# Converting the weights through SBUF and ScalarE instead of in the GpSimd DMAs, in a recurrent-attention and mixture-of-experts layer on 8 cores

## The chip, the cores and the metric

The kernel runs on the 8 cores of one Trainium2 chip. Each core gets 4 of the 32 sequences and its own copy of all weights, and the cores do not talk to each other. The metric is the device time in microseconds of the slowest core. Lower is better.

## What is computed

One layer on x of shape (32, 2048, 1024): a layer norm, a linear recurrence with decay over 16 heads, a mixture of 32 experts (6 chosen for each token) plus a shared expert, and a gated residual.

```python
xn = layernorm(x)
q, k, v = split(xn @ W_qkv.T)            # W_qkv (3072, 1024); k is layer-normed per head
S_t = gamma * S_{t-1} + v_t k_t^T ; y_t = S_t q_t
s = y @ W_o.T                            # W_o (1024, 1024)
h = relu(xn @ up_w[e].T) ** 2            # up_w (32, 512, 1024)
moe = sum_e combine[:, e] * (h_e @ down_w[e].T)      # down_w (32, 1024, 512)
shared = relu(xn @ shared_up.T) ** 2 @ shared_down.T # (2048, 1024), (1024, 2048)
out = x + s * silu(moe + shared)
```

All weights come as f32. The matmuls of the kernel take bf16.

## The kernel before

`build` records instructions with `r.op(engine, fn, waits, inc)` into one list for each engine; `flush` writes each list out in the order of recording. An engine works strictly in that order: an instruction that waits holds up all that is behind it on the same engine, and a DMA is issued only when its turn comes on the engine that issues it. SP (`"sync"`) issues the loads, the stores and the transposing DMAs, GpSimd (`"gpsimd"`) the converting and accumulating DMAs.

The order of the work is this.

- **Weights to bf16 (L158 to L169).** `cast_dma` issues from GpSimd one DMA for each weight tensor or expert. Source is f32 in HBM, destination a bf16 scratch tensor in HBM (`wqkv_bf`, `wo_bf`, `gate_bf`, `up_bf`, `down_bf`, `shup_bf`, `shdown_bf`), so the DMA itself converts. They count on `ldw0`, `ldw0b` (the projections) and `ldw1` (all that the experts use). There are 70 of them, for 167.8 MB of f32 read and 83.9 MB of bf16 written. None waits for anything.
- **Copy of x to the output (L170 to L173).** Four DMAs of 8.4 MB each from GpSimd, behind the casts, copy x into `out` (counter `pf`); the end of the kernel adds the layer's result onto it.
- **Decay tables (L185 to L270).** SP loads small constants, and ScalarE, VectorE and one small matmul make `b_full`, `DT_all`, `a_sm` and others from them.
- **Attention.** 16 steps of 512 tokens. For the first one, `emit_ln(0)` loads x in four tiles of 128 tokens (L327), ScalarE and VectorE normalise them (L331 to L357), SP stores them to `xn_scratch` (L370) and reads them back transposed with 8 DMAs (L376). After that SP issues 8 transposing DMAs for `wqkvT` (L391, which wait for `ldw0` and `ldw0b`) and 8 for `woT` (L398). The first projection matmul (L420) waits for all of these (`WT`). In each step the layer norm of the next is interleaved.
- **Experts.** 8 groups of 1024 tokens; for each group the 4 slices of the shared expert and then the 32 experts. Their weights are read transposed from the bf16 scratch tensors by SP (L740, L745, L752), which wait for all of `ldw1`. This part starts only after attention has ended (`barrier`).
- **End (L1043).** SP waits for the last accumulating stores.

Of the kernel before, what the change touches and what calls it, by code (L numbers as in the profile page):

```python
# [6 lines left out]
BF16 = mybir.dt.bfloat16  # L7
AF = mybir.ActivationFunctionType
# [78 lines left out]
def build(n_batches=4, debug=False, do_attn=True, do_ffn=True,  # L87
# [14 lines left out]
    shup_w = nc.dram_tensor("shup_w", [SI, D], F32, kind="ExternalInput").ap()  # L102
    shdown_w = nc.dram_tensor("shdown_w", [D, SI], F32, kind="ExternalInput").ap()
# [6 lines left out]
    out = nc.dram_tensor("out", [n_batches, L, D], F32, kind="ExternalOutput").ap()  # L110
# [6 lines left out]
    shup_bf = nc.dram_tensor("shup_bf", [SI, D], BF16, kind="Internal").ap()  # L117
    shdown_bf = nc.dram_tensor("shdown_bf", [D, SI], BF16, kind="Internal").ap()
# [5 lines left out]
    with ostack:  # L124
# [6 lines left out]
        sb, psb = mk_alloc(ostack)  # L131
        mksem = lambda name: ostack.enter_context(nc.semaphore(name))

        r = Rec()
        ct = Ctr(mksem("ct"))
        cv = Ctr(mksem("cv"))
        cs = Ctr(mksem("cs"))
        r_cg = Ctr(mksem("cg"))
        ldw0 = Ctr(mksem("ldw0"), 16)
        ldw0b = Ctr(mksem("ldw0b"), 16)  # L140
        ldw1 = Ctr(mksem("ldw1"), 16)
        lcst = Ctr(mksem("lcst"), 16)
        lwT = Ctr(mksem("lwT"), 16)
        lxA = [Ctr(mksem("lxA0"), 16), Ctr(mksem("lxA1"), 16)]
        lxnT = [Ctr(mksem("lxnT0"), 16), Ctr(mksem("lxnT1"), 16)]
        sxn = Ctr(mksem("sxn"), 16)
        ss = Ctr(mksem("ss"), 16)
        lgT = Ctr(mksem("lgT"), 16)
        lxg = [Ctr(mksem("lxg0"), 16), Ctr(mksem("lxg1"), 16)]
        lwe = [Ctr(mksem("lwe0"), 16), Ctr(mksem("lwe1"), 16)]  # L150
        lxl = [Ctr(mksem("lxl0"), 16), Ctr(mksem("lxl1"), 16)]
        lsl = [Ctr(mksem("lsl0"), 16), Ctr(mksem("lsl1"), 16)]
        sto = [Ctr(mksem("sto0"), 16), Ctr(mksem("sto1"), 16)]

        ones_row = sb("ones_row", [1, 128])
        lgb = sb("lgb", [128, H])

        def cast_dma(dst, src, ctr):  # L158
            return r.op("gpsimd", lambda e, d=dst, s=src: e.dma_start(out=d, in_=s),
                        inc=ctr, selfsync=False)  # L160
        cast_dma(wqkv_bf[:, 0:512], w_qkv[:, 0:512], ldw0)
        cast_dma(wqkv_bf[:, 512:1024], w_qkv[:, 512:1024], ldw0b)
        cast_dma(wo_bf, w_o, ldw0)
        cast_dma(gate_bf, gate_w, ldw1)
        for e_ in range(NE):
            cast_dma(up_bf[e_], up_w[e_], ldw1)
            cast_dma(down_bf[e_], down_w[e_], ldw1)
        cast_dma(shup_bf, shup_w, ldw1)
        cast_dma(shdown_bf, shdown_w, ldw1)  # L169
        pf = Ctr(mksem("pf"), 16)  # L170
        for b_ in range(n_batches):
            r.op("gpsimd", lambda e, b_=b_: e.dma_start(out=out[b_], in_=x_in[b_]),
                 inc=pf, selfsync=False)  # L173
# [23 lines left out]
        for n in dstm:  # L197
            r.op("sync", lambda e, d=dstm[n], s=cst[n]: e.dma_start(out=d[:], in_=s),
                 inc=lcst, selfsync=False)
        r.op("sync", lambda e: e.dma_start(out=lgrow[:], in_=log_gamma),  # L200
             inc=lcst, selfsync=False)
        CST = lambda: (lcst, lcst.n)

        v_ones = r.op("vector", lambda e: e.memset(ones_row[:], 1.0), inc=cv)
        s1 = r.op("scalar", lambda e: e.activation(out=lgtmp[:], in_=lgrow[:], func=AF.Exp,
# [3 lines left out]
                  waits=[(cs, s1)], inc=cv)  # L209
# [4 lines left out]
                  waits=[(cs, s2)], inc=cv)  # L214
        with nc.psum_tensor("lg_ps", [128, 512], F32) as lg_ps_t:
# [3 lines left out]
                      waits=[(cv, v2), (cv, v_ones)], inc=ct)  # L219
            v_lgb = r.op("vector", lambda e: e.tensor_copy(out=lgb[:], in_=lg_ps[:, 0:H]),  # L220
                         waits=[(ct, t1)], inc=cv)
        v4 = r.op("vector", lambda e: e.tensor_scalar(
            out=btmp[:].rearrange("p (h d) -> p h d", d=DK),
            in0=lgb[:].unsqueeze(2).broadcast_to([128, H, DK]),
            scalar1=revcol_sb[:, 0:1], scalar2=None, op0=ALU.mult),
            waits=[(cv, v_lgb), CST()], inc=cv)
        r.op("scalar", lambda e: e.activation(out=b_full[:], in_=btmp[:], func=AF.Exp),
             waits=[(cv, v4)], inc=cs)
        v5 = r.op("vector", lambda e: e.tensor_scalar(out=gcs[:], in0=lgb[:], scalar1=float(C),
                                                      scalar2=None, op0=ALU.mult),  # L230
                  waits=[(cv, v_lgb)], inc=cv)
        sgc = r.op("scalar", lambda e: e.activation(out=gcs[:], in_=gcs[:], func=AF.Exp),
                   waits=[(cv, v5)], inc=cs)
        r.op("vector", lambda e: e.memset(gI_z[:], 0.0), inc=cv)
        for pb in range(2):
            r.op("vector", lambda e, pb=pb: e.tensor_tensor(
                out=gI_z[pb * 64:(pb + 1) * 64, :]
# [6 lines left out]
                waits=[(cs, sgc), CST()], inc=cv)  # L244
            r.op("vector", lambda e, pb=pb: e.tensor_copy(
                out=lgQ[pb * 64:(pb + 1) * 64, :],
                in_=lgb[pb * 64:(pb + 1) * 64, pb:H:2]),
                waits=[(cv, v_lgb)], inc=cv)
        v_lgq = cv.n
        vd1 = r.op("vector", lambda e: e.tensor_tensor(  # L250
            out=DT_all[:].rearrange("p (h t) -> p h t", t=C),
            in0=deltaT_sb[:].unsqueeze(1).broadcast_to([128, H, C]),
            in1=lgb[:].unsqueeze(2).broadcast_to([128, H, C]), op=ALU.mult),
            waits=[(cv, v_lgb), CST()], inc=cv)
        sd1 = r.op("scalar", lambda e: e.activation(out=DT_all[:], in_=DT_all[:], func=AF.Exp),
                   waits=[(cv, vd1)], inc=cs)
        r.op("vector", lambda e: e.tensor_tensor(
            out=DT_all[:].rearrange("p (h t) -> p h t", t=C),
            in0=DT_all[:].rearrange("p (h t) -> p h t", t=C),
            in1=causalT_sb[:].unsqueeze(1).broadcast_to([128, H, C]), op=ALU.mult),  # L260
            waits=[(cs, sd1), CST()], inc=cv)
        va = r.op("vector", lambda e: e.tensor_tensor(
            out=atmp[:].rearrange("p (f t) -> p f t", t=C),
            in0=tmod1_sb[:].unsqueeze(1).broadcast_to([128, 8, C]),
            in1=lgQ[:].unsqueeze(2).broadcast_to([128, 8, C]), op=ALU.mult),
            waits=[(cv, v_lgq), CST()], inc=cv)
        r.op("scalar", lambda e: e.activation(out=a_sm[:], in_=atmp[:], func=AF.Exp),
             waits=[(cv, va)], inc=cs)
        decay_s = cs.n
        decay_v = cv.n  # L270
        pstack.close()

        with astack:
            wqkvT = sbA("wqkvT", [128, 8 * 3 * D], BF16)
            woT = sbA("woT", [128, 8 * D], BF16)
            if do_attn:
# [112 lines left out]
                for dc in range(8):  # L389
                    wc = (ldw0, ldw0.n) if dc < 4 else (ldw0b, ldw0b.n)  # L390
                    r.op("sync", lambda e, dc=dc: e.dma_start(  # L391
                        out=wqkvT[:, dc * 3 * D:(dc + 1) * 3 * D],
                        in_=wqkv_bf[:, dc * 128:(dc + 1) * 128], transpose=True),
                        waits=[wc] +
                              ([(cv, decay_v), (cs, decay_s)] if dc == 0 else []),
                        inc=lwT, selfsync=False)
                for dc in range(8):
                    r.op("sync", lambda e, dc=dc: e.dma_start(  # L398
                        out=woT[:, dc * D:(dc + 1) * D],
                        in_=wo_bf[:, dc * 128:(dc + 1) * 128], transpose=True),  # L400
                        waits=[(ldw0, ldw0.n)], inc=lwT, selfsync=False)
                WT = (lwT, lwT.n)

                for isc in range(NSC):
# [3 lines left out]
                    if sc == 0:  # L408
                        last_state_v = r.op("vector", lambda e: e.memset(S_z[:], 0.0),
                                            waits=[(ct, last_Y_t)], inc=cv)  # L410
# [5 lines left out]
                    for fc in range(8):  # L416
                        pp = fc % 2
                        w0 = [ld_xnT, WT, (cv, v_lgb)] + ev_qkv[pp]
                        for dc in range(8):
# [5 lines left out]
                                waits=(w0 if dc == 0 else []),  # L425
                                inc=(ct if dc == 7 else None), selfsync=False)
                        ev_q[fc] = r.op("scalar", lambda e, fc=fc, pp=pp: e.activation(  # L427
                            out=QT[:, fc * SC:(fc + 1) * SC], in_=qkv_ps[pp][:], func=AF.Copy),
                            waits=[(ct, tq)], inc=cs)
                        ev_qkv[pp] = [(cs, ev_q[fc])]  # L430
                    v_qa = r.op("vector", lambda e: e.tensor_tensor(  # L431
                        out=Qa[:].rearrange("p (f c t) -> p f c t", c=4, t=C),
# [3 lines left out]
                        waits=[(cs, ev_q[7]), (cs, decay_s)], inc=cv)  # L436
                    ev_v_tc = [0] * 4
                    v_kln_tc = [0] * 4
                    for tc in range(4):
                        for nch in range(4):  # L440
                            pp = nch % 2
                            w0 = list(ev_qkv[pp])
                            for dc in range(8):
# [7 lines left out]
                                    waits=(w0 if dc == 0 else []),  # L451
                                    inc=(ct if dc == 7 else None), selfsync=False)
                            if nch < 2:
                                ev = r.op("scalar", lambda e, nch=nch, pp=pp: e.activation(  # L454
                                    out=Kf[:, nch * 512:(nch + 1) * 512], in_=qkv_ps[pp][:],
                                    func=AF.Copy),
                                    waits=[(ct, tkv), (cv, last_kln_v)], inc=cs)
                            else:
                                ev = r.op("scalar", lambda e, tc=tc, nch=nch, pp=pp: e.activation(  # L459
                                    out=Vbf[:, tc * D + (nch - 2) * 512:  # L460
                                            tc * D + (nch - 1) * 512],
                                    in_=qkv_ps[pp][:], func=AF.Copy),
                                    waits=[(ct, tkv)], inc=cs)
# [4 lines left out]
                            out=kstat[:, 0:16], in_=kvw, axis=AX.X),  # L468
                            waits=[(cs, cs.n)], inc=cv)
                        s_ksq = r.op("scalar", lambda e: e.activation(  # L470
                            out=sqtmp[:], in_=Kf[:], func=AF.Square),
                            waits=[(cv, last_ksq_v)], inc=cs)
                        last_ksq_v = r.op("vector", lambda e: e.reduce_sum(
                            out=kstat[:, 16:32], in_=sqtmp[:].rearrange("p (h d) -> p h d", d=DK),
# [176 lines left out]
        if do_ffn:  # L651
            bstack = contextlib.ExitStack()
            sbB, psB = mk_alloc(bstack)
            with bstack:
# [385 lines left out]
                    free_s8 = emit_finalize(pend_fin)  # L1040
                    pend_fin = None

        r.op("sync", lambda e: None,  # L1043
             waits=[(sto[0], sto[0].n), (sto[1], sto[1].n)], selfsync=False)

        block = ostack.enter_context(nc.Block())
        r.flush(block)
# [42 lines left out]
```

How the kernel before makes its waits and increments, by code:

```python
                def run(e):  # L75
                    for (wl, fn, inc) in entries:
                        for (sem, v) in wl:
                            e.wait_ge(sem, v)
                        inst = fn(e)
                        if inc is not None:
                            assert inst is not None
                            inst.then_inc(inc[0], inc[1])
```

## Time and profile before

| | us |
|---|---|
| median of 3 runs | 14304.76 |
| the 3 runs | 14304.76, 14323.17, 13972.02 |
| the profiled execution | 13891.38 |
| its span, slowest core (core 6) | 13889.8 |
| spans of the 8 cores | 13777.9 to 13889.8 |
| mean granted TensorE clock of the cores | 0.898 to 0.901 |

| engine | busy us | share of the span |
|---|---|---|
| TensorE matmul | 10118.8 | 73% |
| VectorE | 4123.8 | 30% |
| GpSimd | 2313.3 | 17% |
| ScalarE | 1901.0 | 14% |

The profile is of one execution, on the slowest core. Its page cuts the span in 40 slices of 347 us and gives the busy tenths of each engine in them, the granted TensorE clock and the use of the 16 DMA engines. "SPq" is SP's queue, that is, the issuing of DMAs. The MB of the DMA views count what was written, so a converting DMA counts its bf16 side.

### The profile page before, as it was taken

Reading aid. Unit: us, or ns where it says so; the run is one execution under the profiler, and the core shown is the slowest. Engines: PE = TensorE matmul, PEld = TensorE weight load, DVE = VectorE, ACT = ScalarE, POOL = GpSimd, SP = SyncE. Lnnn points to the kernel's source line nnn. Section 1 sums busy time; section 2 is a strip of 40 time slices with the busy share of each in tenths; the row PEclk is TensorE's granted clock in tenths of the full one; section 3 lists DMA queues with packets and bytes.
Section 4 is the critical chain, followed back from the end, with each engine's and each line's share of the span. In section 5 each row is a group of like instructions: output and inputs, shape, how many; then the busy total and the mean of one; then the engine's idle time right before and its main releaser. Section 6 shows DMA issues by size and latency. Waiting matters only on the chain.

```text
span 13889.8 us, 143813 instructions; the slowest of 8 cores (13777.9 to 13889.8 us)
## 1 busy us (share of the span) xinstructions
PE 10118.8 (73%) x47108; PEld 4378.2 (32%) x47108; DVE 4123.8 (30%) x4310; ACT 1901.0 (14%) x2402; POOL 2313.3 (17%) x1359
## 2 busy tenths in 40 slices
PE   0005555555588888888888888888888888888887
PEld 0002222222233333333333333333333333333333
DVE  0003333333322232233223222322332232223223
ACT  0002222222111111111111111111111111111111
POOL 1000000000022222222222222222222222222222
PEclk9997777777799999999999999999999999999998
DMA  9991111111233343334334333433333343333333
GB/s 112 108 142 40 38 31 31 31 32 34 48 61 61 61 80 61 61 61 82 62 61 83 62 61 60 85 61 61 67 73 61 61 85 61 61 61 74 60 61 67
DMA packets 2694543, 890.86 MB, mean 64 GB/s; under 512 B 2647540, under 2 KB 2654068, under 8 KB 2690948
## 3 DMA queue, kind: packets, MB, share of 16 engines
q1 hardware_dynamic: 2669268, 713.81, 25.9%
q0 software_dynamic: 24560, 167.85, 8.6%
q8 instruction: 408, 6.68, 0.2%
q14 instruction: 307, 2.51, 0.1%
HBM read 252.02 MB, written 184.61 MB: 31 GB/s over the span
## 4 chain that ended last, share of the span: by engine, by line
PE 41%; SPq 34%; DMA 9%; DVE 7%; issue 5%; ACT 3%; DVEq 0%; ACTq 0%; POOL 0%; POOLq 0%
PE h_ps L953 19%; SPq L740 17%; PE dn_ps L988 15%; SPq L745 7%; DMA dnT<-down_bf 7%; SPq L376 6%; PE qkv_ps L445 3%; SPq L391 2%; PE qkv_ps L420 2%; DVE A_bf L552 1%; SPq L752 1%; DMA dnT<-shdown_bf 1%; PE qkv_ps L626 1%; SPq L78 1%; DVE KT_z L517 1%
## 5 line engine op out<-in xcount | busy, mean ns | idle before, releaser
L953 PE MATMUL h_ps<-xnT_g,upT 128*128 128x512 bf16 x18432 | 4579.9, 412 | 1389.5 <-DMA dnT<-down_bf 1251.5
L1003 DVE SCALAR_TENSOR_TENSOR acc<-dn_ps,comb,acc 128x1024 f32<-128x1024 f32 x2048 | 2628.6, 1283 | 6208.8 <-PE dn_ps L988 6201.2
L988 PE MATMUL dn_ps<-dnT,hp_sb 128*128 128x512 bf16 x18432 | 4194.7, 381 | 127.9 <-DVE acc L1011 110.3
L968 POOL TENSOR_TENSOR hp_sb<-hr 128x1024 bf16<-128x1024 bf16 x1152 | 2201.4, 1911 | 7811.4 <-ACT hr L963 7801.2
L953 PEld LDWEIGHTS h_ps<-xnT_g,upT 128*128 128x128 bf16 x18432 | 1907.1, 105 | 4011.6 <-issue 2198.6
L988 PEld LDWEIGHTS dn_ps<-dnT,hp_sb 128*128 128x128 bf16 x18432 | 1729.8, 98 | 2500.1 <-issue 609.0
L963 ACT ACTIVATE hr<-h_ps 128x1024 bf16<-128x1024 f32 x1152 | 1179.7, 1024 | 8812.2 <-PE h_ps L953 8801.4
L420 PE MATMUL qkv_ps<-xnT_sc,wqkvT 128*128 128x512 bf16 x1024 | 255.9, 417 | 1251.9 <-DMA woT<-wo_bf 1054.8
L445 PE MATMUL qkv_ps<-wqkvT,xnT_sc 128*128 128x512 bf16 x2048 | 548.7, 435 | 264.4 <-ACT Kf L454 264.4
L709 POOL MEMSET fence_sb<- 1x8 f32 x1 | 0.1, 95 | 3617.3 <-DMA s_scratch<-s_sb 3617.3
L420 PEld LDWEIGHTS qkv_ps<-xnT_sc,wqkvT 128*128 128x128 bf16 x1024 | 106.8, 105 | 1402.5 <-issue 1304.3
L1011 DVE TENSOR_TENSOR acc<-dn_ps,acc 128x1024 f32<-128x1024 f32 x256 | 313.5, 1225 | 726.7 <-PE dn_ps L988 723.6
L431 DVE TENSOR_TENSOR Qa<-QT,a_sm 128x4096 bf16<-128x4096 bf16 x16 | 36.7, 2293 | 1501.2 <-ACT QT L427 1501.2
L626 PE MATMUL qkv_ps<-woT,yT 128*128 128x512 bf16 x1024 | 343.8, 496 | 142.6 <-ACT s_sb L634 96.5
L445 PEld LDWEIGHTS qkv_ps<-wqkvT,xnT_sc 128*128 128x128 bf16 x2048 | 219.8, 109 | 590.7 <-issue 415.6
L565 PE MATMUL y_ps<-A_bf,Vbf 128*64 128x128 bf16 x1024 | 118.3, 301 | 263.6 <-DVE A_bf L552 263.6
L540 PE MATMUL sc_ps<-QT,KT_z 128*128 128x128 bf16 x1024 | 110.7, 274 | 243.5 <-DVE KT_z L517 243.5
L427 ACT ACTIVATE QT<-qkv_ps 128x512 bf16<-128x512 f32 x128 | 76.4, 597 | 1386.0 <-PE qkv_ps L420 1386.0
L626 PEld LDWEIGHTS qkv_ps<-woT,yT 128*128 128x128 bf16 x1024 | 112.1, 118 | 344.0 <-issue 303.0
L552 DVE TENSOR_TENSOR A_bf<-sc_ps,DT_all 128x1024 bf16<-128x1024 f32 x128 | 156.7, 1225 | 183.1 <-PE sc_ps L540 172.1
L467 DVE TENSOR_REDUCE kstat<-Kf 128x16 f32<-128x1024 f32 x64 | 78.1, 1220 | 430.3 <-ACT Vbf L459 430.3
L565 PEld LDWEIGHTS y_ps<-A_bf,Vbf 128*64 128x64 bf16 x1024 | 91.9, 159 | 289.6 <-issue 289.6
(110 smaller groups left out, 2388.8 us busy)
## 6 DMA issues: line engine op xcount, KB each, us to landing
x_tc<-x SPq DMA_DIRECT2D x64, 512.0 KB, 4.7
up_bf<-up_w POOLq DMA_DIRECT2D x32, 1024.0 KB, 397.3
down_bf<-down_w POOLq DMA_DIRECT2D x32, 1024.0 KB, 406.9
upT<-up_bf SPq DMA_TRANSPOSE x2048, 2.6
out<-gs POOLq DMA_DIRECT2D x64, 512.0 KB, 12.6
xn_scratch<-xn_sc SPq DMA_DIRECT2D x64, 256.0 KB, 4.1
s_scratch<-s_sb SPq DMA_DIRECT2D x64, 256.0 KB, 2.9
dnT<-down_bf SPq DMA_TRANSPOSE x1024, 3.8
```

Source lines behind the costliest of these rows:

```text
L376: r.op("sync", lambda e, dc=dc, buf=buf, t0=t0: e.dma_start(out=xnT_sc[buf][:, dc * SC:(dc + 1) * SC], in_=xn_dram[t0:t0 + SC, dc * 128:(d ...
L420: tq = r.op("tensor", lambda e, fc=fc, dc=dc, buf=buf, pp=pp: e.matmul(qkv_ps[pp][:], wqkvT[:, dc * 3 * D + fc * 128: dc * 3 * D + (fc + 1 ...
L445: pp=pp: e.matmul(qkv_ps[pp][:], xnT_sc[buf][:, dc * SC + tc * 128: dc * SC + (tc + 1) * 128], wqkvT[:, dc * 3 * D + D + nch * 512: dc * 3 ...
L626: e.matmul(qkv_ps[pp][:], yT[:, tc * 1024 + j * 128: tc * 1024 + (j + 1) * 128], woT[:, j * D + n * 512: j * D + (n + 1) * 512], start=(j ...
L740: r.op("sync", lambda e, dc=dc, e_=e_, slot=slot: e.dma_start(out=upT[slot][:, dc * 512:(dc + 1) * 512], in_=up_bf[e_][:, dc * 128:(dc + 1 ...
L745: r.op("sync", lambda e, ic=ic, e_=e_, slot=slot: e.dma_start(out=dnT[slot][:, ic * D:(ic + 1) * D], in_=down_bf[e_][:, ic * 128:(ic + 1) ...
L953: slot=slot, hp=hp, ic2=ic2: e.matmul(h_ps[hp][:, ic2 * 512:(ic2 + 1) * 512], upT[slot][:, dc * 512 + ic * 128: dc * 512 + (ic + 1) * 128] ...
L963: last_relu_s[hp] = r.op("scalar", lambda e, hp=hp: e.activation(out=hr[:, hp * 1024:(hp + 1) * 1024], in_=h_ps[hp][:], func=AF.Relu), wai ...
L968: e.tensor_tensor(out=hp_sb[kb][:, hp * 1024:(hp + 1) * 1024], in0=hr[:, hp * 1024:(hp + 1) * 1024], in1=hr[:, hp * 1024:(hp + 1) * 1024], ...
L988: slot=slot, pp=pp, kb=kb: e.matmul(dn_ps[pp][:, n * 512:(n + 1) * 512], hp_sb[kb][:, ic * 512 + tcl * 128: ic * 512 + (tcl + 1) * 128], d ...
L1003: e.scalar_tensor_tensor(out=acc_[:, idx * D:(idx + 1) * D], in0=dn_ps[pp][:], scalar=comb[:, idx * NE + e_: idx * NE + e_ + 1], in1=acc_[ ...
L1011: e.tensor_tensor(out=acc_[:, idx * D:(idx + 1) * D], in0=dn_ps[pp][:], in1=acc_[:, idx * D:(idx + 1) * D], op=ALU.add),
```

## The change

The cast DMAs on GpSimd are gone. `cast_dma` only notes a job; `emit_casts()`, called after the decay tables and before the first layer norm is recorded, cuts each tensor into pieces of at most 128 x 2048 elements (1.05 MB of f32) and emits three instructions for each: SP loads the piece as f32 into `cstage[sl]`, ScalarE copies it to bf16 in `cbf[sl]`, SP stores it to the scratch tensor. `sl` alternates between two slots. There are 12 pieces of `w_qkv`, 4 of `w_o`, 1 of `gate_w` (32 x 1024), 8 of `shup_w`, 8 of `shdown_w`, and 2 for each of the 64 expert matrices: 161 in all. Rows of a piece are 1024 f32 (4 KB) in `w_o`, `shup_w`, `up_w`, 2048 f32 in `shdown_w`, and 512 f32 (2 KB read, 1 KB written) in `w_qkv` and `down_w`. The order of the jobs has the shared expert's weights ahead of the experts'. The four copies of x to `out` are now the first DMAs that GpSimd issues. The last SP instruction waits for all DMA counters.

```diff
-        def cast_dma(dst, src, ctr):
-            return r.op("gpsimd", lambda e, d=dst, s=src: e.dma_start(out=d, in_=s),
-                        inc=ctr, selfsync=False)
+        cstage = [sb(f"cstage{i}", [128, 2048]) for i in range(2)]
+        cbf = [sb(f"cbf{i}", [128, 2048], BF16) for i in range(2)]
+        cast_jobs = []
+        def cast_dma(dst, srcw, ctr):
+            cast_jobs.append((dst, srcw, ctr))
...
+        def emit_casts():
+            ci = 0
+            for (dstw, srcw, ctr) in cast_jobs:
+                R, W = srcw.shape
+                rows = (2048 * 128 // W) if W <= 2048 else 0
...
+                while r0 < R:
+                    nr = min(rows, R - r0)
+                    sl = ci % 2
...
+                    r.op("sync", lambda e, sv=sv, stg=stg: e.dma_start(
+                        out=stg, in_=sv),
+                        waits=[(cs, ccp[sl])], inc=lcw[sl], selfsync=False)
+                    wl = [(lcw[sl], lcw[sl].n)]
+                    if stw_slot[sl] is not None:
+                        wl.append((stw_slot[sl], stw_slot[sl].n))
+                    ccp[sl] = r.op("scalar", lambda e, sl=sl, pshape=pshape, fw=fw: e.activation(
+                        out=cbf[sl][0:pshape, 0:fw], in_=cstage[sl][0:pshape, 0:fw],
+                        func=AF.Copy),
+                        waits=wl, inc=cs)
+                    r.op("sync", lambda e, dv=dv, sbf=sbf: e.dma_start(
+                        out=dv, in_=sbf),
+                        waits=[(cs, ccp[sl])], inc=ctr, selfsync=False)
+                    stw_slot[sl] = ctr
+                    ci += 1
+                    r0 += nr
...
         decay_s = cs.n
         decay_v = cv.n
+        emit_casts()
         pstack.close()
...
-        r.op("sync", lambda e: None,
-             waits=[(sto[0], sto[0].n), (sto[1], sto[1].n)], selfsync=False)
+        final_waits = [(sto[0], sto[0].n), (sto[1], sto[1].n)]
+        for c_ in [ldw0, ldw0b, ldw1, lcst, lwT, lxA[0], lxA[1], lxnT[0], lxnT[1],
+                   sxn, ss, lgT, lxg[0], lxg[1], lwe[0], lwe[1], lxl[0], lxl[1],
+                   lsl[0], lsl[1], lcw[0], lcw[1], pf]:
+            if c_.n > 0:
+                final_waits.append((c_, c_.n))
+        r.op("sync", lambda e: None, waits=final_waits, selfsync=False)
```

## Rows read from the trace of the kernel before

**Rows 1.** The page, busy tenths of the 40 slices (347 us each)
```profile
PE   0005555555588888888888888888888888888887
DMA  9991111111233343334334333433333343333333
```

**Rows 2.** Waits, whole span: engine, line, releaser: us, times, longest
```profile
PE qkv_ps L420 <- DMA woT<-wo_bf: 1054.8, 1, 1054.8
```

**Rows 3.** Chain that ended last, first 1100 us: start, us, what
```profile
63.45 39.12 DMA xn_scratch<-xn_sc
...
105.49 117.03 SPq L376
...
668.89 124.85 SPq L376
...
793.94 226.47 SPq L391
...
1070.82 16.05 PE qkv_ps L420 x64
```

**Rows 4.** Windows: stretch, length, busy of each engine (x), PEclk, DMA share, GB/s
```profile
100.00:800.00 700.00, 0.00 (x0) 0.00 (x0) 0.00 (x0) 0.00 (x0) 0.00 (x0) 1.00 1.00 108
870.00:1000.00 130.00, 0.00 (x0) 0.00 (x0) 0.00 (x0) 0.00 (x0) 0.00 (x0) 1.00 0.99 157
1075.00:1100.00 25.00, 22.23 (x103) 9.90 (x101) 6.43 (x9) 7.98 (x14) 0.00 (x0) 1.00 0.00 1
```

**Rows 5.** Issues by line on the page: KB each, median us to landing
```profile
up_bf<-up_w POOLq DMA_DIRECT2D x32, 1024.0 KB, 397.3
out<-x POOLq DMA_DIRECT2D x4, 913.0
```

**Rows 6.** DMA queues at 900 to 1000 us: packets, MB, share of 16 engines
```profile
q0 software_dynamic: 266, 15.60, 98.6%
q1 hardware_dynamic: 266, 0.06, 0.3%
```

**Rows 7.** Timeline of SP's queue about 1228 us: start, us, what
```profile
1228.42 2.02 SPq L643 DMA_DIRECT2D s_scratch<-s_sb  x4
1230.54 1.73 SPq L327 DMA_DIRECT2D x_tc<-x  x2
```

**Rows 8.** Line L327 at 1228 to 1245 us: issue ns and landing
```profile
L327 SPq DMA_DIRECT2D x_tc<-x x2: 667/819/971, 1230.5 to 1231.3; - x2
DMA to landing us min/median/max: 5.7/6.0/6.2
```

**Rows 9.** DMA rate in 1228 to 1238 us, 40 slices of 0.25 us
```profile
GB/s 63 107 126 44 3 43 134 179 204 384 418 393 401 410 402 401 402 393 360 336 229 172 295 229 377 344 328 360 311 410 393 279 213 49 33 33 0 0 0 0
```

**Rows 10.** Timeline of VectorE and ScalarE from 21 us: start, us, what
```profile
21.27 2.29 DVE L250 TENSOR_TENSOR DT_all<-deltaT_sb,lgb 128x2048 f32<-128x2048 f32 x1
...
23.70 1.91 ACT L255 ACTIVATE DT_all<-DT_all 128x2048 f32<-128x2048 f32 x1 [4.80 <-DVE DT_all L250]
29.63 1.06 ACT L267 ACTIVATE a_sm<-atmp 128x1024 bf16<-128x1024 f32 x1 [4.01 <-DVE atmp L262]
30.77 1.06 ACT L331 ACTIVATE sqtmp<-x_tc 128x1024 f32<-128x1024 f32 x1
...
37.87 1.06 ACT L331 ACTIVATE sqtmp<-x_tc 128x1024 f32<-128x1024 f32 x1 [1.81 <-DVE xn_sc L357]
```

**Rows 11.** Line L327, whole span: issue ns, and landing of its loads
```profile
L327 SPq DMA_DIRECT2D x_tc<-x x64: 327/340/1695, 3.8 to 3456.8; - x64
DMA to landing us min/median/max: 3.3/4.7/17.5
```

**Rows 12.** DMA queues at 3.8 to 50 us: packets, MB, share of 16 engines
```profile
q0 software_dynamic: 3837, 3.91, 87.9%
```

**Rows 13.** Lines L391 and L398: issue ns min/median/max, first and last start
```profile
L391 SPq DMA_TRANSPOSE wqkvT<-wqkv_bf x8: 3966/4308/226473, 793.9 to 1049.1; - x8
L398 SPq DMA_TRANSPOSE woT<-wo_bf x8: 1218/1262/2050, 1053.2 to 1064.4; - x8
```

**Rows 14.** Timeline of SP's queue: a layer norm's transposes, and the woT transposes
```profile
1053.18 12.49 SPq L398 DMA_TRANSPOSE woT<-wo_bf  x8
...
1218.07 10.26 SPq L376 DMA_TRANSPOSE xnT_sc<-xn_scratch  x8
```

**Rows 15.** Chain, 30 to 1071 us: last tile's end, last load's landing
```profile
62.57 0.82 DVE xn_sc L357
...
1064.40 6.18 DMA woT<-wo_bf
```

**Rows 16.** Line L370, whole span: landing of its stores
```profile
DMA to landing us min/median/max: 2.0/4.1/39.1
```

**Rows 17.** Line L327 at 3 to 60 us, beside the cast DMAs: landing of four loads
```profile
DMA to landing us min/median/max: 13.5/15.1/17.5
```

More of the change, by code:

```diff
@@ L164, in build @@
         cast_dma(gate_bf, gate_w, ldw1)
+        cast_dma(shup_bf, shup_w, ldw1)
+        cast_dma(shdown_bf, shdown_w, ldw1)
         for e_ in range(NE):
@@ L167, in build @@
             cast_dma(down_bf[e_], down_w[e_], ldw1)
-        cast_dma(shup_bf, shup_w, ldw1)
-        cast_dma(shdown_bf, shdown_w, ldw1)
         pf = Ctr(mksem("pf"), 16)
@@ L202, in build @@
         CST = lambda: (lcst, lcst.n)
+        lcw = [Ctr(mksem("lcw0"), 16), Ctr(mksem("lcw1"), 16)]
+        stw_slot = [None, None]
+        ccp = [0, 0]
+        def emit_casts():
[3 more added lines that the diff above has]
+                rows = (2048 * 128 // W) if W <= 2048 else 0
+                assert rows > 0 and 2048 % W == 0 and dstw.shape == (R, W)
+                r0 = 0
+                while r0 < R:
+                    nr = min(rows, R - r0)
+                    sl = ci % 2
+                    if nr % 128 == 0:
+                        cc = nr // 128
+                        sv = srcw[r0:r0 + nr, :].rearrange("(c p) w -> p c w", p=128)
+                        dv = dstw[r0:r0 + nr, :].rearrange("(c p) w -> p c w", p=128)
+                        pshape, fw = 128, cc * W
+                        stg = cstage[sl][0:128, 0:fw].rearrange("p (c w) -> p c w", w=W)
+                        sbf = cbf[sl][0:128, 0:fw].rearrange("p (c w) -> p c w", w=W)
+                    else:
+                        sv = srcw[r0:r0 + nr, :]
+                        dv = dstw[r0:r0 + nr, :]
+                        pshape, fw = nr, W
+                        stg = cstage[sl][0:pshape, 0:fw]
+                        sbf = cbf[sl][0:pshape, 0:fw]
+                    r.op("sync", lambda e, sv=sv, stg=stg: e.dma_start(
[14 more added lines that the diff above has]
+                    r0 += nr
         v_ones = r.op("vector", lambda e: e.memset(ones_row[:], 1.0), inc=cv)
```

## The prediction

> **What bounds the kernel now.** I read the page's slices first. TensorE does nothing in the first three slices of 347 us, and in the same slices the DMA engines are full; afterwards they are at one to four tenths [rows 1]. So the kernel has two parts: a prologue in which weights are converted, and about 12,820 us of attention and experts with TensorE at work. The change touches only the prologue, so I stay there.
>
> The table of waits says what ends TensorE's idle time: one wait of 1054.8 us for the transposed output weights [rows 2]. The chain of work shows why these are late: SP issues a few transposes, and each takes over 100 us instead of a few. There are six pieces of 103 to 125 us on L376 and one of 226 us on L391, and the first matmul starts at 1070.82 [rows 3]. The windows by stage show that they stand behind a full DMA system: share 1.00 at 108 GB/s from 100 to 800 us, then 0.99 at 157 GB/s from 870 to 1000 us, and nothing after 1075 us [rows 4]. The issues by line name the traffic: the experts' cast DMAs land at a median of 397 us after issue, and the four copies of x into `out` at a median of 913 us [rows 5]. The first stage is the casts: 108 GB/s of bf16 written is 216 GB/s of f32 read, and 83.9 MB / 108 = 777 us. The second is the copies: 33.6 MB / 157 = 214 us. Together 991 us, and that is where the flood ends. Nothing else limits the start.
>
> **The change part by part.** I compute the new time of the first matmul; what follows it, 12,820 us, is kept. In attention and the experts neither version has cast traffic [rows 4], `ldw1` is complete long before the experts begin in both, and the order of instructions there is the same.
>
> *Removed:* 777 us of converting DMA on the GpSimd queue. *Added:* 161 pieces, each load, ScalarE copy, store. The question is whether they overlap, and SP's order answers it. Load i+1 stands behind store i in SP's list, and store i waits for copy i, which waits for load i. Two slots are there, but only one load is ever in flight; the only overlap is store i beside load i+1. So the period of a piece is: SP issues store i and load i+1, both move, the load lands, ScalarE copies.
>
> The transfers: nearest is a burst in attention, four stores of 262 KB and two loads of 524 KB, 2.10 MB in all, first issue at 1228.42 and last landing at 1231.3 + 6.2 = 1237.5 at the latest [rows 7, 8]: 9.1 us. The rate within it goes to 410 GB/s [rows 9], so 2.10 MB are 5.1 us of moving and 4.0 us of issue, start and completion. A period moves 1.05 + 0.52 = 1.57 MB: 3.8 + 4.0 = 7.8 us. The copy: a 128x2048 ScalarE instruction takes 1.91 us [rows 10]. Two hand-overs between queues I put at 0.1 us each, as ScalarE starts that one 0.14 us after VectorE has written its input (21.27 + 2.29 = 23.56, then 23.70 [rows 10]). Sum: **9.9 us for a piece**, of which the DMA engines move for less than 4. What is behind these waits: on SP all loads of x, all transposes; on ScalarE the whole layer norm; so TensorE waits for all of it.
>
> Bounds of the period. Below: a lone load of 524 KB lands in 3.3 us at best [rows 11]; with 1.3 us for its second half, 0.4 for the store's issue, copy and hand-overs it is 7.7 us, with the store's bytes costing nothing. Above: 76 pieces (`w_qkv`, `down_w`) have 2 KB rows read and 1 KB rows written, 512 of each. The only small rows in the trace are those of the first cast DMAs, 3837 packets in 46.2 us at 87.9% of 16 engines [rows 12], 169 ns each. At that price 1024 rows are 64 for each engine, 10.8 us, and the period 10.8 + 4.0 + 2.1 = 16.9 us; with the other 84 at 9.9 the mean is 13.2 us. I take 9.9 because the stores of 2 KB rows in the burst run at the full rate.
>
> *Moved:* the copies of x to `out` now start at about 4 us, at once, and run beside the first pieces. Beside such a copy SP's queue gets almost nothing: from 900 to 1000 us the GpSimd queue moved 266 packets of 59 KB and SP's queue 266 packets in turn, 0.06 MB [rows 6]. One piece has 512 rows to load first, so it needs about the whole 214 us. I put the landing of load 0 at **225 us** and count the other 160 from there; the decay tables (ScalarE free at 30.7 us before [rows 10]) are hidden under it, even if their constants also land late. If the pieces did run beside the copies, filling the idle 60% of the period, this would cost some 60 us instead.
>
> The Trainium skill has a rule on this ("DMA: Bandwidth & Descriptors", Queues, rings and completion order): an engine changes queues only at packet boundaries and typically drains 9 to 17 descriptors from one before it turns. By that a piece of 32 descriptors on an engine would be through in two to four turns and the copies would hide; the trace shows one for one, though for transposes. It is a rival below.
>
> *After the last piece,* what stood under the flood before now comes in series and unhindered. Load of x 4.7 [rows 11]; first tile 7.0 (30.77 to the second at 37.87 [rows 10]), three more at 5.4 each, 16.1; its last store 4.1 [rows 16]; 8 transposes of xn 10.3 [rows 14]; 8 of `wqkvT` at 4.3, 34.5 [rows 13]; 8 of `woT` 12.5 [rows 14]; last landing 6.2 [rows 15]. The sum is **95 us**. The tile time includes waits between ScalarE and VectorE; in the flood the last tile was done at 63.4 [rows 15].
>
> *Last instruction:* some twenty more waits, all on counters long complete, at 0.05 us each: 1 us. SBUF gains 24 KB per partition of staging, without effect on time. GpSimd issues 70 DMAs fewer, about 35 us of a queue that then waits until the experts.
>
> Sum: 225 + 160 x 9.9 + 2.5 (last copy and issue) + 95 = 1907 us to the first matmul, against 1071. That is **+836 us**. Against the profiled execution's own 13,891 us: 13,891 + 836 + 1 = **14,728 us**, 6.0% more. The median of the runs shown stands 413 us above the profiled execution and one run only 81 above it; a median of the changed kernel may stand off its own profile in the same way, and the upper end of my range allows for it.
>
> **The rivals.**
>
> *The copies of x hide.* If SP's queue gets its share beside them, their 214 us cost only about 60, and the time is 14,728 - 155 = 14,573 us. For it: four plain loads of x landed in 13.5 to 17.5 us beside the cast DMAs [rows 17]. Against: the packets of the copies are 59 KB [rows 6].
>
> *Small rows are dear.* With a mean period of 13.2 us the first matmul is at 225 + 2112 + 97 = 2434 us, the time 15,255 us. For it: the 169 ns for a small row [rows 12], and that all 8 cores load at once. The skill's "HBM Reference" (Specifications) gives about 358 GB/s per core when both cores of a pair stream; by it the moving takes 4.4 us instead of 3.8 and the sum would be about 90 us more, with no run of this trace showing it.
>
> *Not slower: the pieces run at the DMA engines' rate.* If the chain were limited by bytes and not by its round trips, a period would be 1.57 MB at 410 GB/s, 3.8 us. Then the first matmul is at 225 + 608 + 97 = 930 us, and the time 13,750 us, 1.0% less: plain loads beat converting DMAs, 410 against 216 GB/s read. It decides at a period below 4.7 us, and within 2% (278 us) up to 6.4 us. Against it stands SP's order: the copy (1.9 us) and the latency are in every period, and 3.3 us for the quickest lone load is already most of it. The skill's "DMA: Bandwidth & Descriptors" (Rules for kernel authors) also sends a cast during DMA to GpSimd.
>
> **How the numbers follow.** The forecast, period 9 to 11 us with the copies unhidden: 0.60, own range 14,550 to 14,950. Copies hidden, or a period near the lower bound of 7.7 (14,376): 0.16. Small rows dear: 0.18. Rate-bound: 0.06, nearly all within 2%. The range of 8 in 10 is 14,340 to 15,450: the lower bound of the period below, 15,255 and part of the 413 us above. A measurement of this kernel can tell about 2% from no change: faster 0.01, within 2% 0.06, slower 0.93.
>
> **What would show it right or wrong.** First matmul near 1907 us; ScalarE with 161 copies of 1.9 us about 9.9 us apart; SP's queue waiting for ScalarE each time; DMA share near 0.4 from 225 to 1800 us; nearly no copies before 215 us; from the first matmul to the end 12,820 us as before. Wrong would be: more than one load in flight, a period that differs between 4 KB and 2 KB rows, or a tail that changes, in the granted clock for instance.

## The result, and the profile after

| | before | after |
|---|---|---|
| median of 10 runs, us | 14260.6 | 14818.95 |
| lowest, highest | 13915.98, 14359.55 | 14576.96, 15036.42 |
| profiled execution: slowest core's span | 13889.8 (core 6) | 14576.5 (core 1) |
| first projection matmul of that core | 1070.82 | 1718.70 |
| from there to the end | 12,819 | 12,858 |

The changed kernel is slower: the slowest of ten executions before took 14,359.55 us, the fastest of ten after 14,576.96. In some executions the cores of one die get a lower clock; without those the ratio is 1.0519, with a 95% interval from 1.0405 to 1.0634, and from a profile with such a die only the prologue, in which TensorE does nothing, or stretches at equal granted clock are read below. The forecast was 14,728 us, the profiled execution took 14,578. The first matmul came 648 us later; the forecast was 836.

The page's slices of the changed kernel (364 us each), as in [rows 1]:

```profile
PE   0000155555558888888888888888888888888887
...
ACT  1222222222211111111111111111111111111111
...
DMA  7555411111113334333333433343343333333333
```

TensorE waits four slices instead of three, and the DMA engines are only half used in them: the full flood of before is gone, and yet the prologue is longer. The windows of the changed kernel (stretch, length, busy of each engine with counts, clock, DMA share, GB/s), against [rows 4]:

```profile
10.00:200.00 190.00, 0.57 (x2) 0.49 (x2) 11.62 (x14) 5.96 (x7) 0.00 (x0) 1.00 0.99 163
300.00:1600.00 1300.00, 0.00 (x0) 0.00 (x0) 0.00 (x0) 281.94 (x148) 0.00 (x0) 1.00 0.55 179
```

First come the copies of x to `out` at full DMA share, then 1,300 us at a share of 0.55. The wait of the first matmul, which was 1054.8 us [rows 2]:

```profile
PE qkv_ps L470 <- DMA woT<-wo_bf: 1544.8, 1, 1544.8
```

The chain of waits shows a period (start, us, what):

```profile
512.67 5.92 DMA cstage<-up_w
...
518.79 1.92 ACT cbf L242
520.77 0.38 SPq L246
521.15 0.05 issue
521.24 6.07 DMA cstage<-down_w
...
527.51 1.92 ACT cbf L242
529.49 0.38 SPq L246
```

Load, copy, issue of the store, next load, and nothing beside them. From line L242: 161 copies, the first at 215.8 us, the last at 1626.0, so 8.81 us apart on the mean (8.76 to 8.86 over the cores).

```profile
L242 ACT ACTIVATE cbf<-cstage x161: 1057/1911/1912, 215.8 to 1626.0; 128x2048 bf16<-128x2048 f32 x160, 32x1024 bf16<-32x1024 f32 x1
```

### The profile page after: what moved, and what is told of

It is laid out like the page before. It is cut to its first block, busy times and chain, and to the rows that moved or that the text cites. A ratio compares the mean times of both kernels' runs of the same rounds, so it can differ in the third digit from the quotient of the medians.

```text
span 14576.5 us, 145047 instructions; the slowest of 8 cores (14405.9 to 14576.5 us)
## 1 busy us (share of the span) xinstructions
PE 10147.5 (70%) x47108; PEld 4385.2 (30%) x47108; DVE 4123.4 (28%) x4310; ACT 2208.6 (15%) x2563; POOL 2273.9 (16%) x1289
## 4 chain that ended last, share of the span: by engine, by line
PE 40%; SPq 26%; DMA 15%; DVE 7%; issue 5%; ACT 5%; another core or an unknown queue 1%; DVEq 0%; ACTq 0%; POOL 0%; POOLq 0%
PE h_ps L1003 19%; SPq L790 15%; PE dn_ps L1038 15%; SPq L795 7%; DMA dnT<-down_bf 7%; DMA cstage<-down_w 3%; DMA cstage<-up_w 3%; PE qkv_ps L495 3%; ACT cbf L242 2%; PE qkv_ps L470 2%; DMA dnT<-shdown_bf 1%; SPq L802 1%; DVE A_bf L602 1%; PE qkv_ps L676 1%
## 5 line engine op out<-in xcount | busy, mean ns | idle before, releaser
L1003 PE MATMUL h_ps<-xnT_g,upT 128*128 128x512 bf16 x18432 | 4580.5, 412 | 1404.7 <-DMA dnT<-down_bf 1221.9
L1013 ACT ACTIVATE hr<-h_ps 128x1024 bf16<-128x1024 f32 x1152 | 1180.0, 1024 | 8831.4 <-PE h_ps L1003 8797.0
L242 ACT ACTIVATE cbf<-cstage 128x2048 bf16<-128x2048 f32 x161 | 306.8, 1905 | 1132.6 <-DMA cstage<-down_w 448.8
```

The lines of the kernel that those rows point to most:

```text
L242: ccp[sl] = r.op("scalar", lambda e, sl=sl, pshape=pshape, fw=fw: e.activation(out=cbf[sl][0:pshape, 0:fw], in_=cstage[sl][0:pshape, 0:fw] ...
L1003: slot=slot, hp=hp, ic2=ic2: e.matmul(h_ps[hp][:, ic2 * 512:(ic2 + 1) * 512], upT[slot][:, dc * 512 + ic * 128: dc * 512 + (ic + 1) * 128] ...
L1013: last_relu_s[hp] = r.op("scalar", lambda e, hp=hp: e.activation(out=hr[:, hp * 1024:(hp + 1) * 1024], in_=h_ps[hp][:], func=AF.Relu), wai ...
```

## The experiments

All experiments use plain loads where the kernels have transposing ones. They leave out the transposition: the matmuls get untransposed operands and the output is not the layer's, while the bytes, the waits and the order of instructions are the same. So two controls come first. The replacement is the same at eight of the nine places (the ninth, the 64 KB for `gateT`, is read in another shape):

```diff
-    out=woT[:, dc * D:(dc + 1) * D],
-    in_=wo_bf[:, dc * 128:(dc + 1) * 128], transpose=True)
+    out=woT[:, dc * D:(dc + 1) * D].rearrange("p (a w) -> p a w", w=128),
+    in_=wo_bf[:, dc * 128:(dc + 1) * 128].rearrange("(a p) w -> p a w", p=128))
```

### The two controls

> Control. The kernel before with every transposing load replaced by a plain load of the same bytes in rows of 256 bytes into the same tile, so the matmuls get untransposed operands: the output is not the reference's, the instructions, waits and bytes are. All other experiments have this replacement too. Every theory: same prologue as the kernel before, first matmul at 1060 to 1100 us, the rest within 2% of before unless plain loads are much slower than transposes.

> Control. The changed kernel with the same replacement. Every theory: first load landed at about 215 us, ScalarE copies 8.8 us apart, first matmul near 1719 us, about 640 us later than in the control of before. If the rest of the span (first matmul to end) is as long in both controls, the 50 to 90 us that die 0 lost in the experts part of the profiled changed kernel do not come from the change.

Measured: the control of before has its first matmul at 1035 to 1044 us over the cores and spans of 11,870 to 11,900; the changed control has its first copy at 211 to 213 us, a period of 8.60 to 8.66 us and its first matmul at 1669 to 1681. Core by core the start moves by 627 to 640 us, in the kernels themselves by 626 to 660. So the prologue keeps its shape. What follows it is 1,849 to 1,990 us shorter in the control of before than in the kernel before, for a reason of its own (last section). The profile of the changed control has a granted clock of 0.886 to 0.907, against 0.938 to 0.941 in the control of before, so it does not tell whether the rest is as long. Another execution of it does: there cores 0 to 3 had 0.941 to 0.943, and their spans, 12,493 to 12,527 us, are 623 to 653 us longer than in the control of before, core by core, about what the first matmul moved. The two experiments after it say the same.

### Does the copy lie in the chain? Do the bytes decide?

```diff
+                    ccp[sl] = r.op("scalar", lambda e, ...: e.activation(
+                        out=cbf[sl][0:pshape, 0:fw], in_=cstage[sl][0:pshape, 0:fw],
+                        func=AF.Copy), inc=cs)
                     r.op("sync", lambda e, dv=dv, sbf=sbf: e.dma_start(
```

> The changed control with every ScalarE copy done twice (copies 8.81 us apart in the changed kernel). Theory (one load in flight, so the copy is in every period): 161 x 1.96 us more, period 10.8 us, first matmul 310 to 320 us later than in the changed control. Rival (the period is the bytes of load and store at the DMA engines' rate and the copy lies beside them): nothing moves.

Measured: period 10.58 to 10.64 us, first matmul at 1988 to 2002 us. Core by core it moved by 312 to 331 us. The serial theory holds, and the rival that bytes hide the copy falls. The timeline of this kernel shows the second copy straight in the chain:

```profile
999.16 1.91 ACT L242 ACTIVATE cbf<-cstage 128x2048 bf16<-128x2048 f32 x1 [6.28 <-DMA cstage<-up_w]
1001.16 1.91 ACT L246 ACTIVATE cbf<-cstage 128x2048 bf16<-128x2048 f32 x1
1003.14 0.37 SPq L249 DMA_DIRECT2D up_bf<-cbf  x1
1003.60 0.42 SPq L236 DMA_DIRECT2D cstage<-down_w  x1
1009.82 1.91 ACT L242 ACTIVATE cbf<-cstage 128x2048 bf16<-128x2048 f32 x1 [6.74 <-DMA cstage<-down_w]
```

The second experiment halves the pieces.

```diff
-                rows = (2048 * 128 // W) if W <= 2048 else 0
+                rows = max(1024 * 128 // W, 128)
```

> The changed control with pieces half as large (128 x 1024; shdown_w keeps 128 x 2048), 313 pieces instead of 161, the same bytes. Theory (each period is a round trip with a fixed part): a half piece lands about 4.5 us after issue, with copy 1.06 and 0.6 of issues and hand-overs a period of about 6.2 us; 305 x 6.2 + 8 x 8.8 = 1960 us of pieces, first matmul about 550 us later than in the changed control. Rival (bytes decide): periods halve to 4.4 us and the first matmul stays.

Measured: 5.67 to 5.71 us a period, first matmul at 2061 to 2077 us, 387 to 402 us later than in the changed control. Neither number of the expectation: a fixed part is there, but smaller than I had it. On core 0 the copies run from 211.0 to 1982.8 us; without the 8 large pieces at 8.60 that is (1771.8 - 68.8) / 304 = 5.60 us for a half piece. Less the copies (1.06 and 1.91) a half piece costs 4.54 us and a whole one 6.69. So the bytes of a whole piece are 2 x 2.15 = 4.3 us, the copy 1.9, and **2.4 us are fixed**. Two of the expectations below still have 2.8 us fixed, one of them beside 4.1 for the bytes; with the copy these add up to 8.8, not to the 8.62 measured.

In these two kernels, at the control's clock of about 0.94, the time from first matmul to end is 10,801 to 10,922 us, against 10,829 to 10,860 in the control of before. Core by core they lie between 48 us below and 94 us above it. A second profile of the control of before (0.932 to 0.940) has 10,837 to 10,920, up to 74 us more on one core with nothing changed. No cost of the change behind the prologue stands out of this scatter.

### Is SP's order what keeps one load in flight?

`load(i)` records what the change recorded as the load of piece i; `NS` is the number of slots, 2 here.

```diff
+            for i in range(NS - 1):
+                load(i)
+            for i in range(len(pieces)):
...
+                if i + NS - 1 < len(pieces):
+                    load(i + NS - 1)
...
                 ccp[sl] = r.op("scalar", lambda e, sl=sl, pshape=pshape, fw=fw: e.activation(
...
                 r.op("sync", lambda e, dv=dv, sbf=sbf: e.dma_start(
```

> The changed control (plain loads in place of the transposing ones) with one reordering on SP: the load of piece i+1 is issued before the store of piece i, with the same two slots and counters. The changed control has a period of 8.62 us and its first matmul at 1669 to 1681 us. Theory: two loads are now in flight, and the next thing in the chain is the wait of copy i+1 for store i, which counts on the same counter: 1.9 copy + 0.6 issue and hand-overs + 3.4 to 4 for the store = about 6.0 us a period, first matmul near 1250 us. Rival (the order on SP is not what holds it): first matmul at 1670 us.

Measured: period 5.55 to 5.97 us, first matmul at 1182 to 1251 us, 428 to 497 us earlier than in the changed control, from one reordering. What each copy waits for now is the store of the piece before, as expected (timeline of ScalarE and SP):

```profile
499.01 1.91 ACT L250 ACTIVATE cbf<-cstage 128x2048 bf16<-128x2048 f32 x1 [3.52 <-DMA up_bf<-cbf]
500.99 0.37 SPq L254 DMA_DIRECT2D down_bf<-cbf  x1
501.45 0.46 SPq L237 DMA_DIRECT2D cstage<-up_w  x1
504.49 1.91 ACT L250 ACTIVATE cbf<-cstage 128x2048 bf16<-128x2048 f32 x1 [3.57 <-DMA down_bf<-cbf]
```

It waits for that store only because both slots' stores count on one counter. The next kernel gives each slot its own.

```diff
-                ctr = pieces[i][4]
+                ctr = stc[sl]
...
-                    wprep = (ldw1, ldw1.n)
+                    wprep = [(c_, c_.n) for c_ in stc]
```

> As the load-ahead kernel, but stores count on one counter for each slot, so that copy i+1 does not wait for store i. Theory: a slot's cycle is 2.8 fixed, 1.9 copy and the bytes of two pieces less what the copy hides, about 9 to 10 us for two pieces: period 4.5 to 5.0 us, first matmul near 1050 to 1100 us, about where the control of before has it (1041). Rival (the shared counter does not matter): as the load-ahead kernel.

Measured: period 5.20 to 5.28 us, first matmul at 1128 to 1143. Better by 0.3 to 0.4 us a piece on six cores (core 0: 5.55 to 5.25) and by 0.6 and 0.7 on the other two, less than expected, and still 88 to 102 us later than the control of before. Both theories are off here. Every copy now waits for its own load, and the windows (core 0) show why the load is no quicker:

```profile
600.00:900.00 300.00, 0.00 (x0) 0.00 (x0) 0.00 (x0) 108.82 (x57) 0.00 (x0) 1.00 0.95 299
```

The DMA engines are at a share of 0.95: at 5.2 us a piece there is little left to overlap.

The third step takes four slots of half the size, so `NS` is 4 and three loads go ahead; `shdown_w` goes in two column halves.

```diff
-        cstage = [sb(f"cstage{i}", [128, 2048]) for i in range(2)]
-        cbf = [sb(f"cbf{i}", [128, 2048], BF16) for i in range(2)]
+        cstage = [sb(f"cstage{i}", [128, 1024]) for i in range(4)]
+        cbf = [sb(f"cbf{i}", [128, 1024], BF16) for i in range(4)]
...
-                rows = 2048 * 128 // W
+                rows = 1024 * 128 // W
```

> The changed control with four slots of 128 x 1024 instead of two of 128 x 2048 (the same staging memory), loads issued three pieces ahead, a store counter for each slot; 321 half pieces. Half pieces one at a time took 5.70 us each, against 8.62 for whole ones: 4.1 us for the bytes of a whole piece, 1.9 for its copy, 2.8 fixed. Theory: with three loads in flight only the bytes are left, 161 x 4.1 = 660 us, about 2.05 us a half piece, first matmul near 211 + 660 + 80 = 950 us, 90 us earlier than in the control of before. Rival (converting through SBUF is slower by itself): first matmul later than 1041 us.

Measured: 2.43 to 2.47 us a half piece, first matmul at 1071 to 1086 us. Three loads in flight do not reach the 950 us expected. The windows of this kernel say why:

```profile
500.00:800.00 300.00, 0.00 (x0) 0.00 (x0) 0.00 (x0) 129.73 (x123) 0.00 (x0) 1.00 1.02 322
```

The DMA engines are full at 322 GB/s of loads and stores together, not at 410. The kernel before shows the same sum: casts at 108 GB/s written and twice that read are 324, the copies at 157 each way are 314 [rows 4]. At this rate the 252 MB that conversion reads from and writes to HBM take about 252 / 0.32 = 787 us, whichever of the two ways is taken. So conversion through SBUF can, by this estimate, at best draw level with the converting DMA; it comes to within 27 to 46 us of the control of before, core by core. What crosses HBM is nearly the same in the three uses (322, 324 and 314), what the DMA engines write is not (322, 108 and 157 GB/s). This speaks for HBM as the limit, but no run separates it from the engines.

### What do the copies of x cost, and where?

```diff
-        for b_ in range(n_batches):
-            r.op("gpsimd", lambda e, b_=b_: e.dma_start(out=out[b_], in_=x_in[b_]),
-                 inc=pf, selfsync=False)
...
         emit_casts()
+        for b_ in range(n_batches):
+            r.op("gpsimd", lambda e, b_=b_: e.dma_start(out=out[b_], in_=x_in[b_]),
+                 waits=[(ldw1, ldw1.n)], inc=pf, selfsync=False)
```

> The changed control with the four copies of x to out issued by GpSimd only once all pieces are stored. Both theories: the ScalarE copies start near 31 us instead of 211. Theory (beside these copies SP's queue gets almost nothing): the layer norm's loads, stores and operand loads stand still for the 214 us of the copies, so the first matmul comes back to 1650 us or later, or the first steps lengthen by as much, and the experts begin within 60 us of where they do in the changed control (4207 to 4341 us, attention 2540 to 2660 us long). Rival (the copies hide beside work that uses little DMA): first matmul near 1490 us and attention no longer.

Measured: the copies of ScalarE start at 23.5 us instead of 211 and end near 1420, and the first matmul is at 1682 to 1692 us, where the control has 1669 to 1681. All of the 188 us came back, and before the first matmul: on cores 4 to 7, whose granted clock in attention agrees within 0.01 in the two kernels, attention is 2 us shorter to 9 us longer than in the control. The waits of this kernel (1400 to 1700 us) and SP's timeline show where:

```profile
ACT sqtmp L381 <- DMA x_tc<-x: 110.2, 3, 56.4
```

```profile
1438.10 112.99 SPq L420 DMA_DIRECT2D xn_scratch<-xn_sc  x4
1633.64 4.53 SPq L426 DMA_DIRECT2D xnT_sc<-xn_scratch  x8
```

A load of x is waited for up to 56 us, and the reads of the operands (plain ones here) start only at 1633.6, when the copies are done. In the changed kernel itself, while the copies run (queues at 10 to 200 us):

```profile
q0 software_dynamic: 515, 30.61, 98.2%
q1 hardware_dynamic: 516, 0.28, 0.6%
```

One packet for one packet again, as in [rows 6], and here with plain loads. The two queues also take turns one by one: of the 516 packets of SP's queue, 459 start within 6 ns of the end of one of GpSimd's. The Trainium skill's rule of 9 to 17 descriptors at a turn ("DMA: Bandwidth & Descriptors", Queues, rings and completion order) does not match these records.

```diff
+        for b_ in range(n_batches):
+            r.op("gpsimd", lambda e, b_=b_: e.dma_start(out=out[b_], in_=x_in[b_]),
+                 inc=pf, selfsync=False)
         cast_dma(wqkv_bf[:, 0:512], w_qkv[:, 0:512], ldw0)
```

> The control of before with one part of the change alone: the four copies of x to out are issued ahead of the cast DMAs. The control has its first matmul at 1035 to 1044 us. Theory: both stages are full DMA time in one queue, so their order does not matter: the first matmul starts at 1030 to 1070 us. Rival (the order costs by itself, since the constants and the layer norm's loads stand beside packets of 59 KB): first matmul later than 1100 us.

Measured: first matmul at 1031 to 1041 us, against 1035 to 1044. Moving the copies ahead costs nothing by itself: as long as all of it has to pass before the first matmul, the order does not matter.

### A version that beats both controls: what the first matmul does not need comes later

The DMA engines are at a share of 0.11 in attention, and the experts' weights are needed only at 3,600 us. The kernel keeps the converting DMAs of before and releases most of them in attention. `late` is a list of the shared expert's casts in quarters, then the experts' casts, then the copies of x in 16 pieces.

```diff
+                        if fc == 0:
+                            nl = -(-len(late) // max(1, NSC - isc))
+                            for k_ in range(nl):
+                                d_, s_, c_ = late.pop(0)
+                                r.op("gpsimd", lambda e, d=d_, s=s_: e.dma_start(out=d, in_=s),
+                                     waits=([(ct, tq)] if k_ == 0 else []), inc=c_,
+                                     selfsync=False)
```

> The control of before with only the casts of w_qkv, w_o and gate_w at the start; the experts' casts (the shared expert's in quarters) and the copies of x (in 16 pieces) are spread over the 16 attention steps, five or six at a time, each time released by the first projection matmuls of a step. The control: first matmul at 1041 us, attention 2530 to 2560 us, span 11,900 us. Theory: the DMA engines are little used in attention, so about 60 us of flood per step of 160 us lie beside the projections: first matmul near 150 us, attention as long as in the control, span about 11,000 us. Rival (each burst holds up the loads of x and the operand loads on SP's queue): each step is 30 to 60 us longer, span 11,500 to 12,000 us.

Measured: first matmul at 142 to 149 us, attention 2533 to 2578 us long (control 2530 to 2559), span 11,005 against 11,900. The first matmul comes 892 to 901 us earlier, and the span is 895 us shorter: attention gives nearly nothing back. Its slices (275 us each):

```profile
PE   2555565555999999999999999999999999999998
...
DMA  7542333133333433343334333433433343334333
```

Timed once more beside the control:

> The control of before once more, timed in three rounds beside the kernel with spread casts. Both theories: its undisturbed executions near 11,900 us.

> The kernel with spread casts once more, timed in three rounds. The first profile had the first matmul at 142 to 149 us and a span of 11,005 us against 11,900. Theory: undisturbed executions near 11,010 us, 7 to 8% below the control. Rival (one lucky execution): less than 4% below it.

Measured: the fastest of 5 executions of the control took 11,966 us, the fastest of 6 of the kernel with spread casts 11,005 us, 8.0% less; the first pair gave 7.5% (11,902 and 11,007). The same edit with transposing loads was not tried. Its gain is the 900 us before the first matmul, which the kernel before has too, so about 6.5% of 13,890 us is an estimate from that. It may be too high, since transposes were held up for over 100 us each beside a full flood [rows 3], and how they fare beside these shorter bursts was not seen.

## Why the prediction was right, by its steps

- **Only the prologue is touched.** Right. Of 687 us more span (core 6 before, core 1 after), 648 lie before the first matmul. The other 39 are the difference of two cores: on die 1 the rest is 6 to 21 us shorter than before, on die 0 it is 28 to 119 us longer, at the same granted clock of 0.90. Since the copy-twice and half-piece kernels keep the control's rest within 94 us on every core, and the control itself differs by up to 74 us between two profiles, I take the 39 us for scatter between executions; what causes it on die 0 stays open.
- **Load 0 near 225 us.** Measured 215.8. The copies of x hold SP's queue for their whole time, and the kernel that issues them last shows that they cost as much beside the layer norm's loads as beside the first piece. The rival that they hide falls.
- **One load in flight.** Right, and shown from both sides: a second copy in each period adds its full time, and one reordering on SP takes 2.7 to 3.1 us off each period.
- **9.9 us a piece.** Measured 8.81, and 160 x 1.09 = 174 us of the 188 us by which the first matmul came early. The mis-sized term is the fixed part. I took it from a burst of six DMAs, 4.0 us beyond the bytes, plus 0.2 for hand-overs; SP issues that burst in 3.85 us (1228.42 to 1230.54 + 1.73 [rows 7]), so several issues were in the 4.0, where a period has two of 0.4. The half pieces give 2.4 fixed, where I had 4.2. The bytes I had too cheap, 3.8 against 4.3 us. So part of the accuracy is luck: the two errors, 1.8 too much and 0.5 too little, partly cancel. The changed kernel itself has 0.2 us more in each period than its control; where these lie was not looked at.
- **The lower bound of the period.** It was added up wrongly: 3.3, 1.3, 0.4, 1.9 and 0.2 are 7.1 us, not 7.7, so its time is about 14,280 us and not 14,376. The measured period lies above both.
- **Small rows.** Loads of `down_w` (2 KB rows, stores of 1 KB) land in 6.2 us, of `up_w` (4 KB) in 6.0. The upper bound of 16.9 us, from converting packets of 169 ns, did not apply to plain transfers.
- **95 us after the last piece.** Measured 1628.38 to 1718.70, 90 us.
- **The rival on the other side.** Its mechanism, deeper overlap, was tried: it ends level with before, not ahead. Its price was wrong too. I gave it 410 GB/s, a height kept for a few microseconds [rows 9]; sustained on 8 cores it is 322, so a piece costs 4.9 us and not 3.8, and its point of decision (4.7 us) was not reached in any kernel here. The Trainium skill's figure of about 358 GB/s per core when both cores of a pair stream ("HBM Reference", Specifications) lies nearer, still 11% above what ran here.

## What to carry to other kernels

A queue that works in order makes a pipeline only if the next load is issued ahead of the store that waits; two slots of memory did not do it here (8.6 us a piece against 5.6). Before making a bulk transfer cheaper, ask what needs it: here both ways of converting end at about 320 GB/s, while moving the part that is not needed yet out of the prologue took away 895 of 1,041 us. Beside the copies of x, with packets of 59 KB, SP's queue moved 0.28 MB in 190 us; such a copy belongs where nothing on the other queues is urgent, or in pieces, as in the kernel with spread casts.

## What the runs showed of the hardware

Replacing the transposing loads by plain ones of the same bytes (256-byte rows) took 1,990 us off the kernel before, 13,890 to 11,900. Line by line (issue ns min/median/max), the kernel before and its control:

```profile
L740 SPq DMA_TRANSPOSE upT<-up_bf x2048: 1121/1155/2612, 3817.9 to 13800.7; - x187
```

```profile
L739 SPq DMA_DIRECT2D upT<-up_bf x2048: 359/398/6022, 3692.1 to 11802.1; - x187
```

A transposing load holds SP's queue for 1.16 us, a plain one for 0.40. TensorE waited 1251.5 us for `dnT<-down_bf` in the kernel before and 16.2 in the control, and the `h_ps` matmuls went from 412 to 380 ns, at a mean granted clock of 0.93 and 0.99 in the experts part:

```profile
L950 PE MATMUL h_ps<-xnT_g,upT 128*128 128x512 bf16 x18432 | 4079.4, 380 | 36.1 <-DMA dnT<-shdown_bf 19.1 <-DMA dnT<-down_bf 16.2 <-issue 0.5
```

One such wait in the kernel before (timeline):

```profile
7037.36 11.03 SPq L740 DMA_TRANSPOSE upT<-up_bf  x8
7048.49 5.27 SPq L745 DMA_TRANSPOSE dnT<-down_bf  x4
...
7056.15 9.96 PE L953 MATMUL h_ps<-xnT_g,upT 128*128 128x512 bf16 x32 [4.89 <-DMA dnT<-down_bf]
```

From the moment a slot is free, SP takes 16.4 us to issue the twelve transposes for the next expert; TensorE has 14.2 us of work on the other slot and then waits 4.9 us. So the experts part of the kernel before is held in part by the issue of transposes on SP, and the changed kernel, with the same instructions there, waited 1221.9 us for it; the prediction did not need this and did not look at it. How much of it a kernel that computes the layer could get, for instance from weights stored transposed once, was not tried.
